# Eight PSUM banks for the norm's transposes, and the first expert's weights in column halves with the router behind two jobs

**Profiler page.** One profiled execution on the slowest core, in us unless ns is written; L12 is line 12 of the kernel. 1 busy time (PEld: TensorE's weight loads), 2 busy tenths in 40 slices (PEclk: granted clock), 3 DMA queues, 4 the chain that ended last, 5 costly groups with the idle time before them and its releaser, 6 DMA issues. The chain is left out here.

```text
span 2484.5 us, 39824 instructions
## 1 busy us (share of the span) xinstructions
PE 2317.3 (93%) x14528; PEld 1308.1 (53%) x14528; DVE 1415.6 (57%) x2936; ACT 1138.5 (46%) x2165; POOL 1152.1 (46%) x1396
## 2 busy tenths in 40 slices
PE   6899888968999999999999859999999999999999
PEld 3566544535666666666666534444444444444444
DVE  5766687437999989999999852222222222222221
ACT  3455465447777778877778721111111111111110
POOL 2422327656787878778786324131313131313131
PEclk9799799979999999999999969999999999999999
DMA  4100012127878888888888741101010101010000
GB/s 151 35 19 18 1 60 103 76 102 158 157 149 164 155 167 162 159 155 154 166 151 150 138 152 73 68 34 68 34 68 34 68 34 67 35 67 35 0 0 34
DMA packets 437986, 224.81 MB, mean 90 GB/s; under 512 B 406224, under 2 KB 410320, under 8 KB 433616
## 3 DMA queue, kind: packets, MB, share of 16 engines
q1 hardware_dynamic: 415952, 186.74, 33.0%
q10 hardware_dynamic: 21888, 36.19, 5.6%
HBM read 103.34 MB, written 18.87 MB: 49 GB/s over the span
## 5 line engine op out<-in xcount | busy, mean ns | idle before, releaser
L1955 ACT ACTIVATE sil<-bank 128x512 f32<-128x512 f32 x128 | 76.4, 597 | 772.4 <-PE bank L301 772.4
L1928 POOL TENSOR_SCALAR hh<-h 128x512 f16<-128x512 f32 x128 | 105.1, 821 | 679.4 <-DVE h L2026 679.4
L2026 DVE TENSOR_TENSOR h<-bank,sil 128x512 f32<-128x512 f32 x128 | 88.6, 692 | 530.6 <-PE bank L301 422.8
L1572 ACT ACTIVATE xprob<-bank,xnm 128x1024 f32<-128x1024 f32 (+1 forms) x240 | 220.2, 917 | 185.2 <-DVE xnm L1663 185.0
L1675 DVE SCALAR_TENSOR_TENSOR xparts<-xprob,xri,xparts 128x1024 f16<-128x1024 f32 (+1 forms) x240 | 273.2, 1138 | 3.3 <-ACT xparts L1580 3.2
L1663 DVE TENSOR_REDUCE xnm<-bank 128x1 f32<-128x512 f32 (+1 forms) x256 | 242.9, 949 | 50.7 <-PE bank L301 49.3
L1580 ACT ACTIVATE xparts<-xprob,xri 128x1024 f16<-128x1024 f32 (+1 forms) x240 | 227.7, 949 | 0.0
L299 PE MATMUL bank<-eXTh,ewh_gate 128*128 128x512 f16 x512 | 194.8, 380 | 3.5 <-DVE ewl_gate L1973 3.5
L300 PE MATMUL bank<-eXTh,ewl_gate 128*128 128x512 f16 x512 | 194.8, 380 | 0.0
L301 PE MATMUL bank<-eXTl,ewh_gate 128*128 128x512 f16 x512 | 194.7, 380 | 0.0
L299 PE MATMUL bank<-eXTh,ewh_up 128*128 128x512 f16 x512 | 194.1, 379 | 0.0
(11 more groups left out here) (289 smaller groups left out, 5966.7 us busy)
## 6 DMA issues: line engine op xcount, KB each, us to landing
xkv<-kv_made ACTq DMA_DIRECT2D x64, 256.0 KB, 3.3
raw_gate<-in_gate SPq DMA_DIRECT2D x8, 2048.0 KB, 7.8
raw_up<-in_up SPq DMA_DIRECT2D x8, 2048.0 KB, 7.9
raw_down<-in_down SPq DMA_DIRECT2D x8, 2048.0 KB, 7.8
xwraw<-in_w_group ACTq DMA_DIRECT2D x60, 256.0 KB, 3.4
kv_made<-vst SPq DMA_DIRECT2D x16, 512.0 KB, 4.2
kv_made<-kst SPq DMA_DIRECT2D x16, 512.0 KB, 2.6
kvraw<-in_w_kvx SPq DMA_DIRECT2D x4, 1024.0 KB, 6.7
```

The lines of the kernel that those rows point to most:

```text
L1572: act.activation(prob[prob_of(u)][:, 0:L], SC[u % 2][:, 0:L], ACT.Exp, bias=nm[:, u % 4:u % 4 + 1], accum_out=rs[:, u % 4:u % 4 + 1]).then ...
L1928: pool.tensor_scalar(hh[half][:, f, :], h[i % 2][:], 1.0, 1.0, ALU.mult, ALU.mult).then_inc(h_hi, 1)
L1955: act.activation(sil[i % 2][:], bank[:, 2 * (i % 2), :], ACT.Silu, scale=1.0 / WS).then_inc(silu, 1)
L2026: dve.tensor_tensor(h[i % 2][:], bank[:, 2 * (i % 2) + 1, :], sil[i % 2][:], ALU.mult).then_inc(made, 1)
```

**Starting point.**

- median of three runs: 2484.04 us (2480.91 to 2487.3)
- the profiled execution: 2486.31 us
- its span, first to last instruction: 2484.5 us
- mean granted TensorE clock: 0.966 of 2.4 GHz
- busy: PE, DVE, ACT, POOL: 2317.3, 1415.6, 1138.5, 1152.1 us

**Task.**

```
n = layernorm(x)                                  # 1024 tokens x 512
probs = softmax(n @ router_w.T)                   # 8 experts
w = probs, kept in falling order while the probabilities before stay within 0.9
for e in range(8):
    y = (silu(n @ gate_w[e].T) * (n @ up_w[e].T)) @ down_w[e].T     # 512 -> 1024 -> 512
    x = x + y * w[:, e]
```

**Modification.**

1. **Norm, first and third.** Tile `t` is transposed into bank `t`, so each tile has one of the eight banks to itself, and PE's wait for the low part of tile `t - 2` goes. `norm_lo` can be called for a part of the tiles.
2. **End of group attention.** DVE takes the statistics of the first four tiles, and their reciprocal root, before the last four adds to X. Behind each later add's semaphore it takes those of the other four.
3. **First expert's weights.** Gate and up are loaded as two column halves each, in the order gate, up, gate, up, and then down. POOL and DVE split pieces of 128 x 512. DVE's order becomes: low parts of tiles 0 to 3, pieces of the first halves, low parts of tiles 4 to 7, pieces of the second halves, and the router's low part.
4. **First expert's jobs.** PE starts on gate and up as soon as the first halves and the first four tiles are there. The second halves are waited for before the fifth job. The router comes before the third job (`ROUTE_AT` = 2), and so do the reading of the logits and Exp on ACT, and the routing on DVE.
5. **Semaphores.** The first expert's pieces have their own, so `raw_in`, `w_hi` and `w_lo` of gate and up count from the second expert.

The diff, cut to its core:

```
 def norm_tensor(pe, n, bank, ident):
     for t in range(NT):
         pe.wait_ge(n.s_xn, t + 1)
-        if t >= 2:
-            pe.wait_ge(n.s_lo, t - 1)
         for k in range(KT):
-            ins = pe.transpose(bank[:, t % 2, k * P:(k + 1) * P], ...)
+            ins = pe.transpose(bank[:, t, k * P:(k + 1) * P], ...)
...
+            dve.wait_ge(y_added, BT * (STEPS - 1))
+            for t in range(BT):
+                tile_stats(dve, rows3, X, t)
+            finish_stats(dve, rows3, 0)
             for t in range(BT):
                 project_out(STEPS - 1, t, 1)
-            norm_stats(dve, rows3, X, lambda t: dve.wait_ge(y_added, BT * (STEPS - 1) + max(0, t - BT + 1)))
+            for t in range(BT):
+                dve.wait_ge(y_added, BT * (STEPS - 1) + t + 1)
+                tile_stats(dve, rows3, X, BT + t)
+            finish_stats(dve, rows3, 1)
...
+            for p in range(2):                                    # SP
+                for i in range(2):
+                    part = slice(FF // 2 * p, FF // 2 * (p + 1))
+                    sp.dma_start(raw[i][:, :, part], ins[("gate", "up")[i]][0, :, :, part]).then_inc(first_in[i][p], 16)
+            fetch(2, 0)
+            for i in range(2):
+                wait(first_lo[i], 2 * PW)
+                fetch(i, 1)
...
+            for p in range(2):                                    # POOL
+                for i in range(2):
+                    wait(first_in[i][p], 16)
+                    for k in range(PW):
+                        pool.tensor_scalar(first_piece(wh, i, p, k), first_piece(raw, i, p, k), WS, 1.0, ...)
...
+            for p in range(2):                                    # DVE
+                norm_lo(dve, n, XTh, XTl, bank, range(BT * p, BT * (p + 1)))
+                for i in range(2):
+                    for k in range(PW):
+                        dve.wait_ge(first_hi[i], PW * p + k + 1)
+                        dve.scalar_tensor_tensor(out=first_piece(wl, i, p, k), in0=first_piece(raw, i, p, k), ...)
             dve.wait_ge(rw_hi, 1)
             dve.scalar_tensor_tensor(out=rwl[:], in0=rw[:], scalar=WS, in1=rwh[:], ...)
...
                 for i in range(HT):                               # PE
+                    if first and i == ROUTE_AT:
+                        router()
                     after(pe, made, HT * e + i - 1)
                     for w, done in ((0, gated), (1, upped)):
-                        if i == 0:
-                            pe.wait_ge(w_lo[w], PW * (e + 1))
+                        if first and i == 0:
+                            pe.wait_ge(n.s_lo, BT)
+                            pe.wait_ge(first_lo[w], PW)
+                        if first and i == FT // 2:
+                            pe.wait_ge(first_lo[w], 2 * PW)
+                        if i == 0 and not first:
+                            pe.wait_ge(w_lo[w], PW * e)
```

More of the change, by code:

```diff
@@ L1899, in _, with fetch @@
             sp.dma_start(rw[:], ins["router"]).then_inc(rw_in, 16)
-            def body(e):
+            def fetch(i, e):
+                sp.dma_start(raw[i][:], ins[("gate", "up", "down")[i]][bass.ds(e, 1)]
+                             .rearrange("a p k n -> p (a k) n")).then_inc(raw_in[i], 16)
+            for p in range(2):
[6 more added lines that the diff above has]
+                fetch(i, 1)
+            wait(w_lo[2], PW)
+            fetch(2, 1)
+            with sp.Fori(2, E) as e:
                 for i in range(3):
[L1903 to L1907, removed]
+                    wait(w_lo[i], PW * (e - 1) if i < 2 else PW * e)
+                    fetch(i, e)
             for t in range(NT):
@@ L1944, in _, with read_router, body @@
             act.activation(rwh[:], rw[:], ACT.Copy, scale=WS).then_inc(rw_hi, 1)
[L1945 to L1951, removed]
+            def read_router():
+                act.wait_ge(routed, 1)
+                act.activation(logits[:], bank[:, 4, 0:NT * E].rearrange("p (t e) -> p t e", t=NT), ACT.Copy,
+                               scale=1.0 / WS).then_inc(l_read, 1)
+                act.wait_ge(route, 2)
+                act.activation(prob[:], logits[:], ACT.Exp).then_inc(l_exp, 1)
+            def body(e, first=False):
                 for i in range(HT):
+                    if first and i == ROUTE_AT:
+                        read_router()
                     act.wait_ge(gated, HT * e + i + 1)
@@ L1962, in next_weights @@
                         split_hi(e, i, k)
-            body(0)
+            body(0, first=True)
             with act.Fori(1, E) as e:
@@ L2013, in _ @@
[L2013 to L2018, removed]
@@ L2020, in body, with routing @@
-            def body(e):
+            def routing():
+                nonlocal steps
+                dve.wait_ge(l_read, 1)
+                step(dve.tensor_reduce(m8[:], logits[:], AX.X, ALU.max))
+                step(dve.tensor_tensor(logits[:], logits[:], wide(m8[:]), ALU.subtract))
+                dve.wait_ge(l_exp, 1)
+                step(dve.tensor_reduce(s8[:], prob[:], AX.X, ALU.add))
+                step(dve.reciprocal(r8[:], s8[:]))
+                step(dve.tensor_tensor(prob[:], prob[:], wide(r8[:]), ALU.mult))
+                for e in range(E):
+                    mine = prob[:, :, e]
+                    if e:
+                        dve.tensor_tensor(larger[:, e, :, 0:e], prob[:, :, 0:e],
+                                          mine.unsqueeze(2).broadcast_to([P, NT, e]), ALU.is_ge).then_inc(route, 1)
+                        steps += 1
+                    step(dve.tensor_tensor(larger[:, e, :, e:E], prob[:, :, e:E],
+                                           mine.unsqueeze(2).broadcast_to([P, NT, E - e]), ALU.is_gt))
+                step(dve.tensor_tensor(larger[:], larger[:], prob[:].unsqueeze(1).broadcast_to([P, E, NT, E]), ALU.mult))
+                step(dve.tensor_reduce(before[:].rearrange("p t e -> p (t e)").rearrange("p (e t) -> p e t", e=E),
+                                       larger[:], AX.X, ALU.add))
+                kept = before[:].rearrange("p t e -> p (t e)").rearrange("p (e t) -> p e t", e=E)
+                step(dve.tensor_scalar(kept, kept, TOP_P, 1.0 / WS ** 2, ALU.is_le, ALU.mult))
+                step(dve.tensor_tensor(weight[:], kept, prob[:].rearrange("p t e -> p e t"), ALU.mult))
@@ L2021, in body @@
+            def body(e, first=False):
                 for i in range(HT):
+                    if first and i == ROUTE_AT:
+                        routing()
                     dve.wait_ge(silu, HT * e + i + 1)
@@ L2051, in _, with router @@
             norm_tensor(pe, n, bank, ident)
[L2052 to L2059, removed]
+            def router():
+                pe.wait_ge(rw_lo, 1)
+                pe.wait_ge(n.s_lo, NT)
+                for t in range(NT):
+                    for k in range(KT):
+                        tok = slice(P * t, P * (t + 1))
+                        last = three(pe, bank[:, 4, E * t:E * (t + 1)], XTh[:, k, tok], XTl[:, k, tok], rwh[:, k, :],
+                                     rwl[:, k, :], k == 0, k == KT - 1)
+                last.then_inc(routed, 1)
             def body(e):
+                first = isinstance(e, int) and e == 0
                 for i in range(HT):
                     half, f = i // FT, i % FT
+                    if first and i == ROUTE_AT:
+                        router()
                     after(pe, made, HT * e + i - 1)
                     for w, done in ((0, gated), (1, upped)):
-                        if i == 0:
-                            pe.wait_ge(w_lo[w], PW * (e + 1))
+                        if first and i == 0:
[5 more added lines that the diff above has]
+                            pe.wait_ge(w_lo[w], PW * e)
                         for k in range(KT):
```

50 lines of the change are left out of this document (18 added, 32 removed).

**After the run.** The edit saved 0.65% of the run time.

| | before | after |
|---|---|---|
| median of six runs on one chip | 2485.28 us (2480.91 to 2487.71) | 2469.14 us (2461.57 to 2473.42) |
| ratio, 95% interval | | 0.9935 [0.9917, 0.9954] |
| the profiled execution, its span | 2486.31, 2484.5 us | 2470.25, 2468.5 us |

The forecast was 2468 with a range of 2461 to 2475. The faster side held: 0.65% by the ratio, its whole interval beyond 0.3%.

A forecast was written before the change was run, and what follows sets the result against it. The kernel was taken as PE bound with three uncovered joints: first norm, end of group attention, start of the experts. Gains 6.0 + 5.3 + 4.6 = 15.9 us gave a profiled 2470.4 and a median of 2468, range 2461 to 2475.

The forecast's parts named there:

- The faster side: Whole kernel: faster than before by over 0.3% (7.5 us), chance 0.93.
- First norm: First norm, one bank per token tile: PE's wait goes, last low part at 21.9 instead of 27.89; gain 6.0 us, upper bound.
- Statistics: End of group attention: half of the statistics moves into DVE's idle time before the first residual add; gain 5.3 us.
- The weights: Experts' opening: halved loads and reordered pieces start the third job at 1490.4 instead of 1496.9; gain 6.5 us before the clock.
- the rival with faster loads and no fall: Experts' opening: 2.45 us a half and no clock fall, experts gain 8 to 9, total 2464; chance 0.22.
- The clock: Behind the router: wait and narrow products likelier than not drop PE's clock, costing 1.9 us; bounds 0 and 3.8.
- Edits at no cost: Experts: routing behind the router, an extra Exp table load and later down weights leave the total unchanged.
- the cover: Experts: routing and the third job's h take 8.4 us of the 10.4 before the fifth job, leaving 2.0 us.
- The sum: Whole kernel: first norm 6.0, statistics 5.3 and experts 4.6 add to a 15.9 us gain.
- The rival of the causal stage at the lower clock: Causal stage, 34 to 310 us: 47 us more at the lower clock makes the kernel slower, 2492; chance 0.03.

The follow-up runs named there:

- u_norm: Kernel after with the first norm alone on two banks again, the experts' norm keeping eight; 2473.78 us, ratio to before 0.9952.
- u_stats: Kernel after with all statistics of group attention's end behind the last adds again; 2471.15 us, ratio to before 0.9936.
- u_experts: Kernel after with the experts' program of before (whole weights, router ahead of the jobs) on the eight-bank norm; 2474.1 us, ratio to before 0.9957.
- e_spread: Kernel after with the router in eight parts of twelve products ahead of jobs 3 to 10, routing at job 11; 2470.3 us, ratio to before 0.9939.
- e_best2: Kernel after with most high parts on ACT, router's low part earlier, router in eight parts; second run, 2463.53 us, ratio to before 0.9904.
- again2: Kernel after, unedited, run again on one chip beside the version with three further edits; 2465.67 us, ratio to before 0.9912.
- again: Kernel after, unedited, run once more for a second look at the products behind the router; 2468.32 us.

**Why the prediction was right, and where it wasn't.**

**First norm: right.** Forecast 6.0 as the upper bound, 5.6 measured; the eight low parts took 4.86 us against 4.89 worked out. The rest is their start, 17.42 instead of 17.03: in that execution the x tiles landed 0.4 us later. u_norm shows that the gain is the banks' and that it moves everything behind it.

**Statistics: right.** 5.3 forecast, 5.3 measured, and 5.5 back in u_stats. The stretch itself isn't steady: with the same program it took 16.4 us in u_experts, e_spread and e_best2, because PE's last products ended 1.0 us earlier. Before, after and u_stats are alike in this, so the 5.3 stands. Windows of 11 us from the end of `xtotal`, after first, then e_best2: PE is busy for 9.62 us at a granted clock of 0.69, and for 8.75 at 0.84.

```profile
1435.82:1446.82 11.00, 9.62 (x32) 3.71 (x32) 6.96 (x25) 0.00 (x0) 1.15 (x1) 0.69 0.00 0
```

```profile
1436.74:1447.74 11.00, 8.75 (x32) 3.49 (x32) 7.79 (x26) 0.00 (x0) 1.15 (x1) 0.84 0.01 1
```

**The weights: right in kind, two terms mis-sized.** The first gate product was forecast 10.8 us after the first `xn` and came 10.5 (after) and 10.9 (again2) after; in again, whose load was late, 13.4. But a pair of 512-column pieces cost 1.03 us where POOL and DVE alternate, not 0.52 + 0.61 = 1.13, and the last four low pieces ran alone. The 1.03 could have been read in the earlier trace rows: it is half of the 2.05 that a 1024-column piece took on DVE beside POOL. The 3.4 us between halves, from the x tiles' 2 KB runs, were too dear as well. The loads of u_norm, each with its size and the time from issue to landing; issued at 1459.87, 1460.59, 1461.25 and 1461.92, they land 2.7 us apart:

```profile
raw_gate<-in_gate SPq DMA_DIRECT2D x1, 1024.0 KB, 5.7
...
raw_up<-in_up SPq DMA_DIRECT2D x1, 1024.0 KB, 7.6
...
raw_gate<-in_gate SPq DMA_DIRECT2D x1, 1024.0 KB, 9.7
...
raw_up<-in_up SPq DMA_DIRECT2D x1, 1024.0 KB, 11.7
```

So the router's low part came 23.3 us after the first `xn` instead of 24.4, and PE's wait for it was 0.47 us instead of 1.5. The first gate product also didn't start slowly, as the working had assumed from the earlier trace rows; where it does (u_stats, again, e_spread), up's wait covers most of it. The third job started 26.0 us after the first `xn`, 27.3 forecast: of the difference about 0.4 arose up to the norm's low parts of tiles 4 to 7, 0.7 in the second halves' pieces, and the rest in the router. Taken at the thirteenth Silu and without a fall, the term is 8.0 us (u_norm, u_stats, again2), not 6.5; again's late load leaves 5.6 of it. That is the step that failed, by 1.5 us: the rival with faster loads and no fall had this size.

**The clock: the size right, the likelihood not.** Forecast 1.9 us, in after's profile 8 products at 0.43 instead of 0.22, 1.7 us. "Likelier than not" isn't what the runs show: of five profiles with this router and its wait (after, u_norm, u_stats, again, again2), one falls there. The sentence on the Trainium skill's page "TensorE: Matmul & The Clock Gate", HAM oscillation, by which a group behind a long enough wait starts cold, holds in these five for the first gate product twice and for the third job once. So neither the wait nor the narrow products alone decide it. The chance rested on one wait of the earlier trace rows, of 2.85 us with slow products behind it. The trace before has a longer one 5.6 us ahead of it, 3.03 us, and the product behind it, like the 23 that follow, took 0.27 us:

```profile
1425.03 0.27 PE L299 MATMUL bank<-xpt,xkv 128*128 128x256 f16 x1 [3.03 <-DMA xpt<-xparts]
```

**Edits at no cost: right.** The fifth job didn't wait for `h`; the cover was 2.3 us in again2 (`h` at 1475.21, fifth job at 1477.51), 2.0 forecast. Two table loads of 1.28 us were added. Exp follows its load within 0.01 us (1479.62 + 1.28 to 1480.91); behind the other shown, Silu waits for PE. The page "ScalarE: Activation LUTs", What ACT_TABLE_LOAD costs, of the Trainium skill has 2.66 us with a drain; the trace doesn't show the drain here.

**The sum.** 15.9 forecast, 16.0 measured between the profiled executions, closer than the terms were: the experts gave 1.6 more, the first norm 0.4 less, and the untouched middle took 1.05 back. That middle moves by 12 us between executions of the same program, so an agreement to 0.1 us is luck. The rival of the causal stage at the lower clock found no support: the middles of the kernels with the change lie between 1401.85 and 1414.19, on both sides of the 1412.20 of before, of which there is one profile.

What stays open: what lets the clock fall at the router in one execution and not in another with the same waits, and why SP's second issue took 1.47 and 1.57 us in two profiles (after, again) and 0.61 in the eight others with that load. In those two the router's weights, issued ahead of the halves, landed late as well, 3.4 us after the first `xn` instead of 1.6 to 1.7 in the ten other profiles, so the delay began before that issue ended.

**What to carry to other kernels.**

An engine's pieces that run beside another engine's are costed as pairs, measured side by side: here 1.03 us for a pair on POOL and DVE, 0.62 for the same DVE piece beside ACT. A stall moved in front of something that waits anyway costs nothing, and the same stall behind it costs its whole length, so place narrow or waiting work where another wait covers it. Where runs spread more than the edit is worth, cut the trace at events that both kernels share and compare the stretches.

**What the runs showed of the hardware that was not expected.**

The clock in the opening isn't the program's alone: after, again and again2 are one program, and products were slow in the third job of the first, in the first gate product of the second and in neither of the third. What a level of the clock is worth to transposes shows in the sixteen of tiles 4 to 7, the same in again2 and u_stats: 3.67 us at a granted clock of 0.50 in the one and 2.63 at 1.00 in the other (windows of each). Ahead of them the two programs differ; PE stands idle 5.2 us longer in u_stats.

```profile
1447.28:1451.00 3.72, 3.67 (x16) 3.27 (x16) 3.01 (x3) 3.52 (x7) 3.67 (x5) 0.50 1.05 396
```

```profile
1463.73:1467.50 3.77, 2.63 (x16) 1.68 (x16) 3.06 (x4) 3.77 (x7) 3.71 (x5) 1.00 1.05 393
```

The issue of a 1 MB half on SP took 0.61 us or 1.47; with 1.47 that half landed 8.7 us after its issue began (1454.35 to 1463.06 in after; 7.6 in u_norm), and PE's wait for up was 1.89 us instead of u_norm's 1.31.
